# The one-sequence group first instead of last, its scatter order, and one product for gate and output gate

## The diff under test

The group of one sequence becomes the first, (u, i) = (0, 0), and the full groups follow; `slot` maps a position in the order to the place where its rows stand in `h_all` and `xT_all`, and the host turns the patches by one group and adapts the row marks. The copy of the turned tokens into `xT_all` moves ahead of the wait for the rows' places. The two scatters of the last group move from `route` to the start of GpSimd's part of `expert_phase`. The weights of output gate and memories' gate stand side by side, and one product of 260 columns into bank 1 takes the place of one of 96 into bank 0 and one of 256 into bank 1; the logits are read from columns 256 to 259. `PLACES` is not touched.

```diff
            ("rope_cos", E), ("rope_sin", 128)],
     "l0f": [("w_gate0", KC * NE0), ("b_gate0", NE0), ("w_exp0", KC * NE0 * E), ("b_exp0", E),
             ("ln1_w", E), ("ln1_b", E), ("ln2_w", E), ("ln2_b", E)],
-    "l1": [("w_gate1", KC * MEM), ("w_g", KC * E), ("wq", KC * 128), ("wks", KC * 128), ("wvs", KC * E),
+    "l1": [("w_gg", KC * (E + MEM)), ("wq", KC * 128), ("wks", KC * 128), ("wvs", KC * E),
            ("wk", KC * MEM * 128), ("wv", KC * MEM * E), ("bgk", DECAYS), ("upto", TOK), ("same", TOK), ("seq9", 1),
            ("iota64", SLOT), ("window_m", MCOLS), ("window_s", DALL - DM), ("hsel", H1),
            ("bmask9", 3 * SEQS), ("bmask17", SEQS), ("w_o", KC * E), ("w_r", KC * NE1), ("norm_w", E)],
...
         def tokens(u, i):
 
 
-            return LAST_TOK if isinstance(i, int) and (u, i) == (1, PAIRS - 1) else TOK
+            return LAST_TOK if isinstance(i, int) and (u, i) == (0, 0) else TOK
+
+        def slot(u, i):
+
+
+            return (2 * i + u - 1) % GROUPS if isinstance(i, int) else 2 * i + u
 
         def nth(i, k, per_half, u):
 
...
                 yield
                 pe.wait_ge(landed["late"], 32)
                 pe.wait_ge(turn_copied["b"], nth(i, 0, TB, u))
-                gate_product(u, tk, "w_gate1", MEM).then_inc(gate["b"], 1)
-                rows_product(u, tk, 1, C["w_g"], E).then_inc(g_prod, 1)
+                rows_product(u, tk, 1, C["w_gg"], E + MEM).then_inc(gate["b"], 1)
                 yield
                 pe.wait_ge(by_step, nth(i, 0, 1, u))
                 x1 = [xTs[u][:, c * 128:c * 128 + TOK] for c in range(KC)]
...
                     if n == 0:
                         pe.wait_ge(w_landed, 16)
                         pe.wait_ge(placed_rows[0], PAIRS + 1)
-                    pe.wait_ge(x_kept[n % 2], n // 2 + 2)
+                    pe.wait_ge(x_kept[(n + 1) % 2], (n + 1) // 2 + 2)
                     if n >= 2:
                         pe.wait_ge(sh_inner, n - 1)
                     for f in range(FF // 128):
...
                 yield
                 softmax_exp(u, tk, "b", nth(i, 0, 2, u), MEM, pr)
                 yield
-                act.wait_ge(g_prod, nth(i, 0, 1, u))
+                act.wait_ge(gate["b"], nth(i, 0, 2, u))
                 A(gs[u][:tk, :], PS[u][:tk, 1, 0:E], ACT.Copy).then_inc(g_copied, 1)
                 yield
                 act.wait_ge(sh_prod, nth(i, 0, 1, u))
...
             def route(u, i):
                 tk = tokens(u, i)
                 yield
+                pool.wait_ge(turn_copied["b"], nth(i, 2, TB, u))
+                G.tensor_copy(view(xT_all[:], slot(u, i) * TOK, [GROUPS * TOK, KC], [1, TOK]),
+                              view(xT[u][:], 2 * TOK, [TOK, KC], [1, TOK])).then_inc(x_kept[u], 1)
+                if (u, i) == (1, PAIRS - 1):
+                    return
                 pool.wait_ge(cleared, (NE1 + 1) * 16)
                 pool.wait_ge(placed_rows[u], i + 2)
-                G.tensor_copy(view(xT_all[:], (2 * i + u) * TOK, [GROUPS * TOK, KC], [1, TOK]),
-                              view(xT[u][:], 2 * TOK, [TOK, KC], [1, TOK])).then_inc(x_kept[u], 1)
                 for j in (0, 1):
                     G.indirect_dma_start(xs_d, bass.IndirectOffsetOnAxis(row_u[u][:tk, j:j + 1], 0),
                                          xn_row[u][:tk, :], None).then_inc(scattered[u], 16)
...
                 normalize(u, tk, "b", h, xn)
                 yield
                 dve.wait_ge(gate["b"], nth(i, 0, 2, u))
-                mark(V.tensor_copy(lg4[u][:tk, 0:MEM], PS[u][:tk, 0, 0:MEM]))
+                mark(V.tensor_copy(lg4[u][:tk, 0:MEM], PS[u][:tk, 1, E:E + MEM]))
                 two_largest(own, u, tk, "b", MEM, lg4)
                 mark(TS(t9[u][:tk, :], C["eight"][:tk, 0:MEM], ixf[u][:tk, 0:1], None, ALU.is_equal))
                 wait()
...
                    view(rs4[u][:tk], 0, [1, H1], [0, DV]), ALU.mult).then_inc(gated, 1)
                 yield
                 dve.wait_ge(projected["b"], nth(i, 0, 1, u))
-                TT(view(h_all[:tk], (2 * i + u) * E, [1, E]), h[u][:tk, :], PS[u][:tk, 1, 0:E], ALU.add)
+                TT(view(h_all[:tk], slot(u, i) * E, [1, E]), h[u][:tk, :], PS[u][:tk, 1, 0:E], ALU.add)
                 mark(TT(h[u][:tk, :], h[u][:tk, :], PS[u][:tk, 1, 0:E], ALU.add))
                 statistics(own, u, tk, "b", h)
                 yield
...
                 yield
                 dve.wait_ge(counted_rows, nth(i, 0, 1, u))
                 wait()
-                TS(xn_row[u][:, ROW:ROW + 1], xn_row[u][:, ROW:ROW + 1], float(2 * TOK), None, ALU.add)
+                TS(xn_row[u][:, ROW:ROW + 1], xn_row[u][:, ROW:ROW + 1], float((slot(u, i) - slot(u, i - 1)) * TOK) if isinstance(i, int) else float(2 * TOK), None, ALU.add)
                 mark(STT(psum[u][:tk, :], pc[u][:tk, 0:1], 1e-20, pc[u][:tk, 1:2], ALU.add, ALU.add))
                 mark(TT(place[u][:tk, :], held[:tk, :], PS[u][:tk, 0, 16:16 + NE1], ALU.add))
                 wait()
...
 
         block_ctx.close()
         phase1.close()
-        expert_phase(nc, ctx, PS, C, arena, w_landed, h_all, xT_all, held, sh_added, scattered, out_stored, experts_d, xs_d, out_d)
-
-
-def expert_phase(nc, ctx, PS, C, arena, w_landed, h_all, xT_all, held, shared_added, scattered, out_stored, experts_d, xs_d, out_d):
+        expert_phase(nc, ctx, PS, C, arena, w_landed, h_all, xT_all, held, xn_row[1], row_u[1], placed_rows[1], sh_added, scattered, out_stored, experts_d, xs_d, out_d)
+
+
+def expert_phase(nc, ctx, PS, C, arena, w_landed, h_all, xT_all, held, xn_last, row_last, placed_last, shared_added, scattered, out_stored, experts_d, xs_d, out_d):
 
 
     def sb(name, shape, dt=F32):
...
     @block.gpsimd
     def _(pool):
         G = nc.gpsimd
+        pool.wait_ge(placed_last, PAIRS + 1)
+        for j in (0, 1):
+            G.indirect_dma_start(xs_d, bass.IndirectOffsetOnAxis(row_last[:TOK, j:j + 1], 0), xn_last[:TOK, :],
+                                 None).then_inc(scattered[1], 16)
         pool.wait_ge(out_stored, GROUPS * 16)
         for t in range(ALL):
             j = TILE[t][1]
...
     a["b_exp0"] = inp["L0_ffn_expert_b"]
     for n in ("ln1_w", "ln1_b", "ln2_w", "ln2_b"):
         a[n] = row(inp[f"L0_ffn_{n}"])
-    a["w_gate1"], a["w_g"] = rows(inp["L1_attn_w_gate"]), rows(inp["L1_attn_w_g"])
+    a["w_gg"] = rows(np.concatenate([inp["L1_attn_w_g"], inp["L1_attn_w_gate"]], 1))
     a["wq"], a["wks"], a["wvs"] = rows(inp["L1_attn_w_q"]), rows(inp["L1_attn_w_ks"]), rows(inp["L1_attn_w_vs"])
     a["wk"] = rows(inp["L1_attn_w_k"].transpose(1, 0, 2).reshape(E, -1))
     a["wv"] = rows(inp["L1_attn_w_v"].transpose(1, 0, 2).reshape(E, -1))
...
     zero = np.zeros(128, f)
     marks = [np.stack([zero, zero, B * S + lane, zero], 1)]
     for u in (0, 1):
-        marks.append(np.stack([zero, zero, lane + (u - 2) * TOK, zero], 1))
+        marks.append(np.stack([zero, zero, lane + (u - 3) % GROUPS * TOK, zero], 1))
     a["row_marks"] = np.concatenate(marks, 1)
     a["eight"] = row(np.arange(NE1, dtype=f))
     a["step_e"] = row(np.ones(NE1, f))
...
     x = inp["x"].reshape(B, 4, 16, 4, 16, 3).transpose(0, 1, 3, 2, 4, 5).reshape(B, PATCHES, FEAT)
     xt = np.zeros((GROUPS * SEQS, S, FEAT), x.dtype)
     xt[:B, 1:] = x
-    xt = xt.reshape(GROUPS, TOK, FC, 128).transpose(0, 3, 2, 1).reshape(GROUPS, 128, FC * TOK)
+    xt = np.roll(xt.reshape(GROUPS, TOK, FC, 128), 1, axis=0).transpose(0, 3, 2, 1).reshape(GROUPS, 128, FC * TOK)
     tok = np.arange(TOK)
     seq, pos = tok // S, tok % S
     masks = np.zeros((4, 32, 3, TOK), np.float32)
```

More of the change, by code:

```diff
@@ L391, in tower_kernel @@
         by_step, q_spread, fused, fuse_copied = (sem(n) for n in ("by_step", "q_spread", "fused", "fuse_copied"))
-        (g_prod, sh_prod, vs_prod, sh_copied, routed, counted, onehot, weighted, gathered, xg_copied, oh_turned,
+        (sh_prod, vs_prod, sh_copied, routed, counted, onehot, weighted, gathered, xg_copied, oh_turned,
          oh_copied, qm_prod, qm_copied, vm_prod, z_prod, z_ready, lned, sig_in, sig_out,
@@ L395, in tower_kernel @@
          rms_ms, rms_ready, gs_ready, gs_scaled, g_copied) = (sem(n) for n in (
-            "g_prod", "sh_prod", "vs_prod", "sh_copied", "routed", "counted", "onehot", "weighted", "gathered",
+            "sh_prod", "vs_prod", "sh_copied", "routed", "counted", "onehot", "weighted", "gathered",
             "xg_copied", "oh_turned", "oh_copied", "qm_prod", "qm_copied", "vm_prod",
```

## The program it belongs to

```python
def reference(x, cls_tok, ...):                 # x: 64 images of 64x64x3; hidden size 256
    h = tokens(x) @ L0_tok_W                    # 16 patches of 768 for each image
    h = concat([cls_tok, h], axis=1)            # 17 tokens for each image
    h = h + attention(layernorm(h))             # 16 heads of 16
    h = h + ffn0(layernorm(h))                  # attention with rotary, then 8 experts, top 2, layer norms
    h = h + memories(layernorm(h))              # below
    h = h + experts(layernorm(h))               # 8 experts of 512, top 2, and a shared one
    return h                                    # 64 x 17 x 256

def memories(x):                                # 4 memories, capacity 9 of the 17 tokens
    rw, sel = top_k(softmax(x @ w_gate), 2)     # the memories' gate, 4 columns
    tx = dispatch(x, sel)
    o = combine(gated_linear_attention(tx @ wq, tx @ wk, tx @ wv, decays(tx)), rw) \
        + gated_linear_attention(x @ wq, x @ wks, x @ wvs, decays(x))
    g = x @ w_g                                 # the output gate, 256 columns
    return (rms_norm(o) * norm_w * silu(g)) @ w_o
```

## Where the time went without the edit

| | before |
|---|---|
| median of three runs | 898.16 us |
| profiled execution: its own time | 899.32 us |
| profiled execution: span | 897.5 us |
| TensorE (PE) busy | 784.5 us, 87% |
| VectorE (DVE) busy | 517.7 us, 58% |
| ScalarE (ACT) busy | 363.6 us, 41% |
| GpSimd (POOL) busy | 209.4 us, 23% |

### One profiled run, no edit

One profiled execution on the slowest core, in us unless ns is written; L12 is line 12 of the kernel. 1 busy time (PEld: TensorE's weight loads), 2 busy tenths in 40 slices (PEclk: granted clock), 3 DMA queues, 4 the chain that ended last, 5 costly groups with the idle time before them and its releaser, 6 DMA issues. The chain is left out here.

```text
span 897.5 us, 16676 instructions
## 1 busy us (share of the span) xinstructions
PE 784.5 (87%) x6338; PEld 570.1 (64%) x6338; DVE 517.7 (58%) x1623; ACT 363.6 (41%) x1001; POOL 209.4 (23%) x249
## 2 busy tenths in 40 slices
PE   4778988988988988989979889889779789999996
PEld 3556766766756756757757657656457587666664
DVE  1347567566576576685685684674564545444442
ACT  1334524524514515515416325324234245555553
POOL 2001312312312222222222213124122101222222
PEclk8799998999999999998999989989899989999999
DMA  9990000001000001000010000020046152222210
GB/s 366 337 285 1 1 2 12 2 1 45 1 1 13 1 7 39 2 12 2 1 38 8 1 12 1 2 82 2 1 175 281 50 152 40 44 45 48 45 24 1
DMA packets 23904, 49.01 MB, mean 55 GB/s; under 512 B 3677, under 2 KB 20353, under 8 KB 22289
## 3 DMA queue, kind: packets, MB, share of 16 engines
q1 hardware_dynamic: 17584, 41.23, 13.0%
q0 software_dynamic: 6096, 5.14, 3.9%
q10 hardware_dynamic: 144, 1.57, 0.5%
HBM read 31.97 MB, written 16.87 MB: 54 GB/s over the span
## 5 line engine op out<-in xcount | busy, mean ns | idle before, releaser
L1546 PE MATMUL ps<-arena,xsT 128*128 x192 | 90.3, 593 | 0.0
L483 PE MATMUL ps<-arena,xT 128*119 128x256 f32 (+1 forms) x240 | 72.8, 430 | 19.6 <-DVE xT L1212 16.0
L1046 POOL TENSOR_TENSOR rstd<-ve,roots 119x1 f32<-119x1 f32 (+1 forms) x60 | 34.8, 580 | 235.4 <-DVE ve L1131 235.2
L600 PE MATMUL ps<-arena,xT 128*119 128x512 f32 (+1 forms) x160 | 77.7, 611 | 0.0
L847 ACT ACTIVATE xT<-ps 128x238 f32<-128x238 f32 x70 | 26.0, 371 | 101.6 <-PE ps L467 101.5
L483 PEld LDWEIGHTS ps<-arena,xT 128*119 128x119 f32 (+1 forms) x240 | 41.7, 195 | 33.3 <-DVE xT L1212 20.6
L1679 POOL DMA_INDIRECT out_dram<-y,row_no x24 | 37.2, 1550 | 102.5 <-ACT y L1646 102.5
L884 ACT ACTIVATE arena<-ps,mxh 119x119 f32<-119x119 f32 x160 | 43.0, 384 | 26.2 <-DVE mxh L1204 26.1
L884 ACT ACTIVATE area<-ps,mxh 119x119 f32<-119x119 f32 (+1 forms) x160 | 40.3, 354 | 32.3 <-DVE mxh L1204 32.3
L1204 DVE TENSOR_REDUCE mxh<-ps 119x4 f32<-119x476 f32 (+1 forms) x80 | 45.5, 604 | 12.8 <-PE ps L554 12.5
L1546 PEld LDWEIGHTS ps<-arena,xsT 128*128 128x128 f32 x192 | 34.7, 191 | 24.2 <-issue 22.9
(11 more groups left out here) (320 smaller groups left out, 1772.9 us busy)
## 6 DMA issues: line engine op xcount, KB each, us to landing
arena<-in_experts SPq DMA_DIRECT2D x8, 1536.0 KB, 10.2
expert_rows<-blank_row SPq DMA_DIRECT2D x8, 1170.0 KB, 12.6
arena<-in_l SPq DMA_DIRECT2D x1, 3882.0 KB, 27.1
arena<-in_patches SPq DMA_DIRECT2D x10, 357.0 KB, 3.5
xs<-expert_rows SPq DMA_DIRECT2D x24, 130.0 KB, 2.1
arena<-in_l SPq DMA_DIRECT2D x1, 2789.0 KB, 12.5
arena<-in_l0f SPq DMA_DIRECT2D x1, 2700.0 KB, 18.4
arena<-in_experts ACTq DMA_DIRECT2D x1, 1536.0 KB, 7.4
```

Source lines behind the costliest of these rows:

```text
L483: last = mm(PS[u][:tk, bank, 0:n], xT[u][:, (at + c) * TOK:(at + c) * TOK + tk], w[:, c * n:(c + 1) * n], start=(c == 0), stop=(c == KC - 1))
L600: last = mm(PS[u][:tk, 1 + j % 3, :], xT[u][:, c * TOK:c * TOK + tk], C["w_exp0"][:, c * NE0 * E + j * 512:c * NE0 * E + (j + 1) * 512], s ...
L1046: G.tensor_tensor(rstd[u][:tk, :], ve[u][:tk, :], roots[:tk, 0:1], ALU.pow).then_inc(rstd_ready[half], 1)
L1546: last = mm(PS[u][:, 1 + p, :], xsT[u][:, c * 128:(c + 1) * 128], view(arena[:], e_at + (p * KC + c) * FF, [1, FF]), start=(c == 0), stop= ...
```

## A guess before measuring

Full woven steps were taken as nearly bound by TensorE, the rest waits of the chains. Terms: 898.2 - 7.5 + 1.5 + 1 - 3.5 - 2.5 = 887 us, range 880 to 895 us.

## Measured

Change in run time: -1.0%.

The changed kernel takes 889.1 us (median of 4 runs, 888.77 to 891.15) against 898.11 us for the kernel before beside it. The ratio is 0.9899, with a 95% interval of 0.9876 to 0.9922: about 9 us, or 1.0%, faster. The profiled execution took 891.15 us, with a span of 889.4 us.

The account below looks back on a forecast made before the run.

Parts of the forecast that it names:

- the boundary between the two blocks: Second block's start: with both scatters behind the boundary it follows the last VectorE work instead; 2.5 us saved.
- the small group in the bare first stretch: First front: shorter exponentials save 4.3 us, shorter transposes, maxima and score products about 3 us; 7.5 us by estimate.
- the last woven step: Full front put last, beside a full back: costs about 1.5 us over the 64.7 us before.
- the last back: Full back at the end of the first block: costs perhaps 1 us more than 58.4 us.
- its strongest rival: Last two steps' order suits only a small group, first stretch gains less: about 902 us; slower was given 0.05.
- the rival's three numbers: Last full front 5.8 us more, full back loses 5 us, first stretch gains only 4.3 us.
- The first woven step: Small back beside a full front: should take about 65 us; the small group's steps give nothing more.
- The forecast's reading that the chain of the back holds this step: Last woven step: took 64.7 us with TensorE busy only 53.7, so the back's chain of waits holds it.
- the forecast's three terms for it: Group order: first stretch saves 7.5 us, full front last costs 1.5 us, full back at the end 1 us.
- The one product for both gates: Each group drops two matmuls of 0.31 us, 6 us over ten; counted as 3.5 us saved.
- The step that failed: Woven steps: nearly bound by TensorE, so dropped matmuls shorten them; 3.5 us of 6 us counted.

## Afterwards

### Why the prediction was right, with terms that were not

The kernel was forecast at 887 us, in a range of 880 to 895 us, and took 889.1 us. The direction and the range held; of the terms two were far too small and one has the wrong sign, so that the total came out so near is in part luck. In what follows a ratio is a kernel's time over that of the kernel before on the same chip.

**The main cause is the boundary between the two blocks.** The forecast counted 2.5 us, which is what lies between the end of VectorE's last addition at 715.6 us and the end of GpSimd's last scatter instruction at 718.1 us, and left 3.7 us of the 6.2 us idle standing: it took the end of the instruction for the end of the scatter.

```profile
715.15 0.42 DVE L1445 TENSOR_TENSOR h_all<-h_all,ps 119x256 f32<-119x256 f32 x1 [0.54 <-PE ps L807]
```

The block waited for the rows to land: the kernel before issued its last scatter at 717.07 us, such a scatter landed 3.1 us after its issue, and the next block began at 721.3 us. With the scatters behind the boundary TensorE's idle time there fell from 6.20 to 0.79 us, and moving them alone took the kernel before from 899.93 to 892.96 us (ratio 0.9927, or 6.6 us; in the traces some 1.6 us of it come from a higher clock in the second block). In the Trainium skill the page "Perfetto Trace Analysis", section "DMA Instruction — SWDGE (GPSIMD)", says that the profiler's end of such an instruction is the end of making descriptors and not of moving data; the trace agrees, with 1.07 us for the instruction and 3.1 us to the landing. Nothing that counts was hurt later: in the second block the scatters took a median of 6.2 us to land, the last at 721.3 us; SyncE, which fetches the gathered rows from 722.95 us on, waited 0.2 us for it, and TensorE had no gap in its first 60 us there.

**The first front gained more than forecast.** Forecast were 7.5 us for the small group in the bare first stretch; the trace shows 9.3 us, though the granted clock there was 0.65 in place of 0.82. An exponential took 250 ns, as the small shape had before. Which of the other shorter instructions gave the rest was not taken apart. With the new order of the groups alone the stretch was only 7.9 us shorter.

**The price of the full group at the end was underrated.** The forecast let the last woven step grow by 1.5 us and the last back by 1 us, and named as its strongest rival that a fixed order laid for a small group might cost 5.8 us there. (With the forecast's other terms kept the rival's three numbers give 898.7 us, not the 902 us that it stated.) The step grew by 4.5 us (64.0 to 68.5) and the back by 1.1 us. The first woven step, forecast at about 65 us with nothing for it in the sum, took 67.5 us, 1.3 us more than before, at a clock of 0.92 against 0.95. With the order of the other steps in its place the last woven step took 62.6 us, the back behind it 62.6 us in place of 59.6, and the kernel had a ratio of 0.9846: in that step the order was the cost, not the full group. The forecast's reading that the chain of the back holds this step at about 65 us falls with it. So the new order of the groups, run alone, is worth only 3.7 us by its ratio (896.92 against 899.93 us, ratio 0.9959), where the forecast's three terms for it make 5.0 us.

**The one product for both gates cost time inside the change.** Forecast were 3.5 us. With two products again the changed kernel took 887.92 us (ratio 0.9880, 0.9865 to 0.9895), and beside it with the one product 891.60 us (ratio 0.9912, 0.9898 to 0.9926). The step that failed is that TensorE time saved in a woven step shortens it. The seven full steps took 454.1 us before and 453.4 us after, and 454.0 us in the changed kernel with two products.

The saving itself is smaller than forecast. The product that went is four short matmuls of 0.63 us together, and the wider one takes 1.11 in place of 1.05 us: at full clock TensorE is 0.40 us further on behind it, some 4 us over ten groups by estimate, and not 6. And the logits come later. The projections of the front's first and second attention cut a step into halves, and in the first half at full clock the gate's product alone was done 8.40 us after the start, the common one 8.89 us after it. On VectorE the last maximum of the other group's attention stands behind the routing, and it slipped by the same 0.49 us (from 10.89 to 11.38 us after the start); four exponentials follow it, and TensorE waited for them. Before, the half step begins at 333.54 us:

```profile
344.43 0.65 DVE L1204 TENSOR_REDUCE mxh<-ps 119x4 f32<-119x476 f32 x1
345.58 1.37 PE L564 MATMUL ps<-pack_route,area 119*119 119x119 f32 x8
```

In the changed kernel it begins at 325.31 us:

```profile
336.69 0.65 DVE L1211 TENSOR_REDUCE mxh<-ps 119x4 f32<-119x476 f32 x1
336.96 0.65 PE L569 MATMUL ps<-pack_route,area 119*119 119x119 f32 x4
338.54 0.67 PE L569 MATMUL ps<-pack_route,area 119*119 119x119 f32 x4 [0.93 <-ACT area L888]
```

The half step took 30.03 us in place of 29.54. With that maximum put ahead of the routing the waits for the exponentials were gone and the half step took 29.01 us, so this is what held it. But the kernel did not become faster: it took 889.56 us against 891.60 us, with intervals that overlap (0.9888 to 0.9922 and 0.9898 to 0.9926), and the seven steps were as long as ever, for the half behind each short one ran at a clock of 0.95 in place of 1.00 and took 1.6 us more.

That explains why the product gave nothing in the steps, and not that it cost something. The loss lies behind them: in the traces the kernel with two products is ahead by 1.0 us in the last woven step, 2.2 us in the last back and 1.6 us in the second block. Its mean clock was 0.953 to 0.955, that of the kernel with one product beside it 0.943 to 0.949. In the last back TensorE was busy for 3.27 of 4 us ahead of a wait with the one product and fell from 2.4 to 1.2 GHz; with two it was busy for 3.58 us and stayed at full clock. In the Trainium skill the page "TensorE: Matmul & The Clock Gate", section "What's actually happening", says that the clock follows how busy TensorE has lately been; these two windows agree, but the window behind them, busy for 2.02 of 4 us with two products, kept its full clock, so that they do not show what decides it. That the one product brings the lower clock is therefore likely and not shown.

Why the one product did help the kernel before, by 3.4 us by its ratio (896.72 against 899.93 us), stays open: the runs show that its worth changed sign with the rest of the change, and that the clock differs, but not what sets the stretches at half clock in a given kernel.

The errors cancelled. By the ratios the forecast had 4.1 us too little for the scatters (2.5 against 6.6), and 1.3 us too much for the order (5.0 against 3.7) and 6.4 us too much for the product (3.5 gained against 2.9 lost).

### What to carry to other kernels

In this kernel a block that ends behind a scatter ended when the rows had landed: what only the next block's late part reads is best sent from that block. Where the pieces of two groups are woven in a fixed order, an order laid for a small group goes with that group, and has to be laid anew when another takes its place. TensorE time saved just ahead of a wait need not shorten anything: read which result the wait is for, and whether the saving made it later. And before a difference of a few microseconds is put down to a part of a change, look whether it lies in the stage that the part touches.

### What the runs showed of the hardware that was not expected

- The shorter program can have the lower clock. With 40 matmuls fewer the changed kernel ran at a mean granted clock of 0.943 to 0.949 in its five runs, and with them back at 0.953 to 0.955 in four, 3.7 us faster.
- Half a step at full clock made 1.03 us shorter (30.04 to 29.01 us) was followed by one 1.6 us longer (34.03 to 35.66 us) with 0.95 of the clock, and the seven steps took 453.9 us against 453.7 us.
- The same 64 matmuls at the start of the second block took 7.38 us at a granted clock of 1.00, 9.12 us in the kernel before and 10.27 us with the one product alone, where the clock of the first 10 us was 0.82 and 0.70.
- A scatter of the last group's 17 rows landed 3.1 us after its issue with nothing beside it and 6.0 us after it beside the stores of the output; one of 119 rows took 3.4 and 6.2 us.
